# The bias of the up projection moved into the low-rank stack, and the low part of its rows made by one VectorE operation

### Which function is being tuned?

```python
def dequant4bit(q, scale):
    return (q.astype(jnp.float32) - 7.5) * jnp.repeat(scale, BLOCK, axis=1)
w_up = dequant4bit(w_up_q, w_up_scale).T
y1 = x1 @ w_up + b_up + x1 @ w_up_lora_a @ w_up_lora_b
x2 = jax.nn.relu(y1)
w_down = dequant4bit(w_down_q, w_down_scale).T
y2 = x2 @ w_down + b_down + x2 @ w_down_lora_a @ w_down_lora_b
x = x + y2
```

### What was edited?

The bias of the up rows is no longer added by ScalarE and VectorE. `upB` and `uS` grow from 96 to 128 rows. Rows 96 and 97 of the raw stack both hold the bias; after ScalarE has rounded them, SyncE loads a row of zeros over raw row 96, and GpSimd's subtraction, now over rows 64 to 127 instead of 32 rows, turns row 96 into minus the high part and row 97 into the low part, with -1 and 1 against them in `uS`. All four subtractions wait for that load (before: each for its own high part). In the loop GpSimd's subtraction is gone: VectorE takes max(PSUM, 0) minus the high part in one operation.

```diff
-        upB_raw = sb("upB_raw", [STACK, F], F32, e)
+        upB_raw = sb("upB_raw", [P, F], F32, e)
-        low_rows, last_rows = slice(2 * LR, 4 * LR), slice(4 * LR, 6 * LR)
+        last_rows, low_rows, bias_rows = slice(2 * LR, 4 * LR), slice(4 * LR, 6 * LR), slice(6 * LR, P)
+        bias_high = 6 * LR
...
             for j in range(EARLY, SLOTS):
                 load_step(j)
+            sp.wait_ge(lora_h, UP_B)
+            sp.dma_start(upB_raw[bias_high:bias_high + 1, :], no_row).then_inc(bias_in, 16)
...
             for i in range(UP_B):
-                at = slice(i * (F // UP_B), (i + 1) * (F // UP_B))
-                pool.wait_ge(lora_h, i + 1)
+                at, low_and_bias = slice(i * (F // UP_B), (i + 1) * (F // UP_B)), slice(low_rows.start, P)
+                pool.wait_ge(bias_in, 16)
                 pool.wait_ge(*((lora_l, i) if i else (q_rstd, TT)))
-                nc.gpsimd.tensor_tensor(upB[low_rows, at], upB_raw[low_rows, at], upB[low_rows, at].bitcast(F32), ALU.subtract).then_inc(lora_l, 1)
+                nc.gpsimd.tensor_tensor(upB[low_and_bias, at], upB_raw[low_and_bias, at], upB[low_and_bias, at].bitcast(F32),
+                                        ALU.subtract).then_inc(lora_l, 1)
...
             for j in range(HT):
-                pool.wait_ge(x2f_ready, j + 1)
-                if j >= X2:
-                    pool.wait_ge(down_ready, j - X2 + 1)
-                nc.gpsimd.tensor_tensor(x2[1][j % X2][:], x2f[j % 2][:], x2[0][j % X2][:].bitcast(F32), ALU.subtract).then_inc(x2l_ready, 1)
                 if 2 <= j and j + PREP - 2 < HT:
                     weight_low(j + PREP - 2)
...
+                if i == UP_A_ROUND:
+                    nc.scalar.activation(uS[bias_rows, :], cst[bias_rows, C_SIGN:C_SIGN + 1].to_broadcast([P - STACK, T]), ACT.Copy).then_inc(uh, 1)
...
-                nc.scalar.activation(x2[0][j % X2][:], up_bank[j % 3][:, 0:T], ACT.Relu, bias=ffn[:, C_BUP + j:C_BUP + j + 1]).then_inc(relu_ready, 1)
+                nc.scalar.activation(x2[0][j % X2][:], up_bank[j % 3][:, 0:T], ACT.Relu).then_inc(relu_ready, 1)
...
                 dve.wait_ge(relu_ready, j + 1)
-                if j >= 2:
-                    dve.wait_ge(x2l_ready, j - 1)
-                nc.vector.tensor_scalar(x2f[j % 2][:], up_bank[j % 3][:, 0:T], ffn[:, C_BUP + j:C_BUP + j + 1], 0.0, ALU.add, ALU.max).then_inc(x2f_ready, 1)
+                if j >= X2:
+                    dve.wait_ge(down_ready, j - X2 + 1)
+                nc.vector.scalar_tensor_tensor(out=x2[1][j % X2][:], in0=up_bank[j % 3][:, 0:T], scalar=0.0, in1=x2[0][j % X2][:].bitcast(F32),
+                                               op0=ALU.max, op1=ALU.subtract).then_inc(x2l_ready, 1)
...
                 if j >= 3:
                     pe.wait_ge(relu_ready, j - 2)
-                    pe.wait_ge(x2f_ready, j - 2)
+                    pe.wait_ge(x2l_ready, j - 2)
...
+    sign = np.where(lane == 6 * LR, -1.0, np.where(lane == 6 * LR + 1, 1.0, 0.0)).astype(np.float32)[:, None]
...
-        "up_b": np.tile(up_b, (2 * COPIES, 1)),
+        "up_b": np.concatenate([np.tile(up_b, (2 * COPIES, 1)), np.repeat(b_up, 2, 0), np.zeros((P - STACK - 2, F), np.float32)], 0),
+        "no_row": np.zeros((1, F), np.float32),
```

More of the change, by code:

```diff
@@ L72 @@
 C_TAB, C_KVR, C_KVO, C_KVA, C_LANE, C_SLOT, C_BASE, N_INT = np.cumsum([0, NBLK, 1, 1, B, KT, 2, 1]).tolist()
-C_ID, C_SEL, C_ORD, C_INV, C_EIGHT, C_QS, C_KS, N_CST = np.cumsum([0, P, B, B, HALF, B, HD, HD]).tolist()
-C_BUP, C_UPA, C_DNA, C_BDN, N_FFN = np.cumsum([0, HT, KD * LR, HT * LR, D]).tolist()
+C_ID, C_SEL, C_ORD, C_INV, C_EIGHT, C_SIGN, C_QS, C_KS, N_CST = np.cumsum([0, P, B, B, HALF, B, 1, HD, HD]).tolist()
+C_UPA, C_DNA, C_BDN, N_FFN = np.cumsum([0, KD * LR, HT * LR, D]).tolist()
 def two_pi_parts():
@@ L88, in two_pi_parts, with build @@
     return parts + [float(np.float32(rest))]
-def build(nc, ints, own_pages, csts, masks_in, xT, x_rows, x_own, wq, wkv, wo, kv_rows, w_steps, s_up_in, s_dn_in, ffn_in, up_b, dn_b, out):
+def build(nc, ints, own_pages, csts, masks_in, xT, x_rows, x_own, wq, wkv, wo, kv_rows, w_steps, s_up_in, s_dn_in, ffn_in, up_b, no_row, dn_b, out):
     keep = ExitStack()
@@ L108, in build @@
         e = ExitStack()
-        upB_raw = sb("upB_raw", [STACK, F], F32, e)
+        upB_raw = sb("upB_raw", [P, F], F32, e)
         e.close()
         x2 = [[sb(f"x2{p}{i}", [P, T], F32R) for i in range(X2)] for p in "HL"]
-        x2f = [sb(f"x2f{i}", [P, T]) for i in range(2)]
         xo = sb("xo", [P, TT, D])
@@ L115, in build @@
         dnA = sb("dnA", [P, HT, STACK], F32R)
-        uS, vS = sb("uS", [STACK, T], F32R), sb("vS", [STACK, T], F32R)
+        uS, vS = sb("uS", [P, T], F32R), sb("vS", [STACK, T], F32R)
         dnB_raw, dnB = sb("dnB_raw", [STACK, D]), sb("dnB", [STACK, D], F32R)
-        upB = sb("upB", [STACK, F], F32R)
+        upB = sb("upB", [P, F], F32R)
         s_up, s_dn = sb("s_up", [P, F]), sb("s_dn", [P, D])
@@ L234, in build @@
         full, high, low_up, low_dn = sem("full"), sem("high"), sem("low_up"), sem("low_dn")
-        up_ready, relu_ready, x2f_ready, x2l_ready, down_ready = [
-            sem(n) for n in ("up_ready", "relu_ready", "x2f_ready", "x2l_ready", "down_ready")]
+        up_ready, relu_ready, x2l_ready, down_ready = [sem(n) for n in ("up_ready", "relu_ready", "x2l_ready", "down_ready")]
+        bias_in = sem("bias_in")
         lora_v_ready, lora_vh, lora_vl, acc_ready = [sem(n) for n in ("lora_v_ready", "lora_vh", "lora_vl", "acc_ready")]
@@ L631, in _ @@
             act.wait_ge(u_ready, 1)
-            nc.scalar.activation(uS[:], u_bank[0:STACK, 0:T], ACT.Copy).then_inc(uh, 1)
+            nc.scalar.activation(uS[0:STACK, :], u_bank[0:STACK, 0:T], ACT.Copy).then_inc(uh, 1)
             weight_high(PREP - 1, 0)
@@ L981, in _ @@
             dequantise(PREP - 1, 0)
-            dve.wait_ge(uh, 1)
+            dve.wait_ge(uh, 2)
             nc.vector.tensor_tensor(uS[last_rows, :], u_bank[last_rows, 0:T], uS[last_rows, :].bitcast(F32), ALU.subtract).then_inc(ul, 1)
@@ L1269, in constants @@
     order = [T * b + SHIFT for b in range(B)]
-    csts = [np.eye(P, dtype=np.float32), sel.astype(np.float32), every(order), every(inv), every(range(B))]
+    csts = [np.eye(P, dtype=np.float32), sel.astype(np.float32), every(order), every(inv), every(range(B)), sign]
     j = np.arange(KQ * P)
@@ L1303 @@
     up_b = hidden_tiles(get("L0_ffn_w_up_lora_b").T).transpose(2, 1, 0).reshape(LR, F)
+    b_up = hidden_tiles(get("L0_ffn_b_up")).transpose(2, 1, 0).reshape(1, F)
     wo = width_tiles(get("L0_cond_Wo")).transpose(2, 1, 0).reshape(D, D)
@@ L1315 @@
         "s_dn_in": np.repeat(get("L0_ffn_w_down_scale").T, P // NB, 0),
-        "ffn_in": np.concatenate([hidden_tiles(get("L0_ffn_b_up")).reshape(P, HT), width_tiles(get("L0_ffn_w_up_lora_a")).reshape(P, -1),
+        "ffn_in": np.concatenate([width_tiles(get("L0_ffn_w_up_lora_a")).reshape(P, -1),
                                   hidden_tiles(get("L0_ffn_w_down_lora_a")).reshape(P, -1), everywhere(get("L0_ffn_b_down"))], 1),
-        "up_b": np.tile(up_b, (2 * COPIES, 1)),
+        "up_b": np.concatenate([np.tile(up_b, (2 * COPIES, 1)), np.repeat(b_up, 2, 0), np.zeros((P - STACK - 2, F), np.float32)], 0),
+        "no_row": np.zeros((1, F), np.float32),
         "dn_b": np.tile(get("L0_ffn_w_down_lora_b"), (2 * COPIES, 1)),
@@ L1328 @@
     nc = _bacc.Bacc("TRN2", target_bir_lowering=False, num_devices=1)
-    order = ["ints", "own_pages", "csts", "masks_in", "xT", "x_rows", "x_own", "wq", "wkv", "wo", "kv_rows", "w_steps", "s_up_in", "s_dn_in", "ffn_in", "up_b", "dn_b"]
+    order = ["ints", "own_pages", "csts", "masks_in", "xT", "x_rows", "x_own", "wq", "wkv", "wo", "kv_rows", "w_steps", "s_up_in", "s_dn_in", "ffn_in", "up_b", "no_row", "dn_b"]
     args = [nc.dram_tensor(n, per_core[0][n].shape, mybir.dt.from_np(per_core[0][n].dtype), kind="ExternalInput").ap() for n in order]
```

### Where does the old version spend its time?

The page is one execution under the profiler, slowest core; times in us unless marked ns, Lnnn a source line. Parts: engine busy times, 40 slices in busy tenths (PEclk is TensorE's granted clock), DMA queues, the critical chain, the costliest instruction groups (busy, mean ns, idle before and its releaser), DMA issues.

```text
span 147.1 us, 2238 instructions; the slowest of 8 cores (143.3 to 147.1 us)
## 1 busy us (share of the span) xinstructions
PE 124.7 (85%) x724; PEld 99.3 (67%) x724; DVE 114.8 (78%) x252; ACT 72.4 (49%) x206; POOL 89.6 (61%) x85
## 2 busy tenths in 40 slices
PE   6508929998999999999776999989998887868991
PEld 6404325885766887878665999877777775757880
DVE  0649708699989477989799579999999999998132
ACT  4002207899385889696862564444444334432110
POOL 2303660399996048659895067777777797979400
PEclk9955996999999999999999999999999999999999
DMA  4998898089999003999300000444444400000004
GB/s 101 178 240 311 49 84 266 31 219 261 295 302 354 12 0 96 284 270 383 121 2 0 0 0 4 123 163 143 143 143 147 143 0 0 0 0 0 4 0 145
DMA packets 5596, 18.45 MB, mean 125 GB/s; under 512 B 656, under 2 KB 1296, under 8 KB 5232
## 3 DMA queue, kind: packets, MB, share of 16 engines
q1 hardware_dynamic: 4816, 16.44, 36.3%
q0 software_dynamic: 480, 1.57, 7.1%
q10 hardware_dynamic: 288, 0.29, 0.8%
HBM read 17.77 MB, written 0.52 MB: 124 GB/s over the span
## 4 chain that ended last, share of the span: by engine, by line
PE 37%; POOL 24%; DVE 14%; DMA 11%; issue 9%; ACT 1%; ACTq 0%; DVEq 0%; POOLq 0%
PE bank L1008 23%; POOL low L441 13%; POOL x2L L457 8%; DMA xg<-x_rows,id_i 6%; DMA own<-own_pages 5%; PE bank L1143 5%; PE bank L1127 4%; DVE full L942 3%; DVE low L947 2%; PE bank L1028 2%; PE bank L1044 2%; POOL rstd L362 1%; POOL xo L464 1%; DVE found L680 1%; PE bank L1035 1%
## 5 line engine op out<-in xcount | busy, mean ns | idle before, releaser
L594 ACT ACTIVATE high<-full 128x512 fp32r<-128x512 f32 x32 | 19.9, 631 | 28.4 <-DVE full L942 28.4
L441 POOL TENSOR_TENSOR low<-full,high 128x512 fp32r<-128x512 f32 x16 | 26.5, 1658 | 7.1 <-ACT high L594 7.0
L457 POOL TENSOR_TENSOR x2L<-x2f,x2H 128x256 fp32r<-128x256 f32 x16 | 17.3, 1089 | 10.9 <-DVE x2f L989 10.9
L1008 PE MATMUL bank<-x1H,high 128*128 128x256 f32 x64 | 19.2, 301 | 5.4 <-POOL low L441 5.4
L942 DVE SCALAR_TENSOR_TENSOR full<-int,s_dn 128x512 f32<-128x512 int32 x16 | 22.9, 1432 | 0.0
L1008 PEld LDWEIGHTS bank<-x1H,high 128*128 128x128 f32 x64 | 12.0, 188 | 10.2 <-POOL low L441 10.1
L942 DVE SCALAR_TENSOR_TENSOR full<-int,s_up 128x512 f32<-128x512 int32 x16 | 18.0, 1127 | 0.0
L1008 PE MATMUL bank<-x1H,low 128*128 128x256 f32 x64 | 18.0, 281 | 0.0
L1008 PE MATMUL bank<-x1L,high 128*128 128x256 f32 x64 | 17.9, 280 | 0.0
L947 DVE TENSOR_TENSOR low<-full,high 128x512 fp32r<-128x512 f32 x16 | 14.8, 922 | 0.0
L577 ACT ACTIVATE sm<-sm,shift,rstd 128x384 f32<-128x384 f32 x16 | 11.3, 703 | 6.4 <-DVE shift L906 6.4
(11 more groups left out here) (179 smaller groups left out, 323.7 us busy)
## 6 DMA issues: line engine op xcount, KB each, us to landing
int<-w_steps SPq DMA_DIRECT2D x16, 512.0 KB, 9.6
wq_raw<-wq SPq DMA_DIRECT2D x2, 512.0 KB, 10.2
wkv_raw<-wkv SPq DMA_DIRECT2D x2, 512.0 KB, 11.7
s_up<-s_up_in SPq DMA_DIRECT2D x1, 1024.0 KB, 12.5
wo_raw<-wo SPq DMA_DIRECT2D x1, 1024.0 KB, 7.1
upB_raw<-up_b SPq DMA_DIRECT2D x1, 768.0 KB, 9.4
xT_raw<-xT SPq DMA_DIRECT2D x1, 512.0 KB, 7.9
xo<-x_own SPq DMA_DIRECT2D x1, 512.0 KB, 15.8
```

What stands on the lines that cost most here:

```text
L441: nc.gpsimd.tensor_tensor(low_w, full_w, high_w.bitcast(F32), ALU.subtract).then_inc(low_up, 1)
L457: nc.gpsimd.tensor_tensor(x2[1][j % X2][:], x2f[j % 2][:], x2[0][j % X2][:].bitcast(F32), ALU.subtract).then_inc(x2l_ready, 1)
L594: nc.scalar.activation(half_of(slots[j % SLOTS][HIGH], half), half_of(slots[j % SLOTS][FULL], half), ACT.Copy).then_inc(high, 1)
L1008: mm = nc.tensor.matmul(dst, w, m, start=(first and i == 0), stop=(last and i == len(pairs) - 1))
```

### What were the times without the change?

| what | us |
|---|---|
| median of 3 runs | 149.12 (147.86 to 149.24) |
| profiled execution, time and span of its slowest core | 148.86 and 147.1 |
| GpSimd begins the low part of `upB`, ends that of `wo` | 55.7, 72.4 |
| GpSimd's low parts of `upA` and `dnA` | 0.6 and 2.1 |
| last high part of `upB` done on ScalarE | 60.4 |
| `wo` load and six weight loads issued | 55.4 to 61.6 |
| output projection begins on TensorE | 74.5 |
| feed-forward part begins on TensorE | 83.2 |
| the step-by-step pattern of the loop | about 95 to 135 |

### What happened to the run time?

Run time went up by 1.6%.

| | median us | ratio to the kernel before (95% interval) |
|---|---|---|
| before, in the same job | 148.86 | |
| after | 150.42 (149.36 to 151.43) | 1.0159 (1.0095 to 1.0223) |

By the ratio the kernel became 1.6% slower; the medians differ by 1.56 us. The ratio leaves out executions in a second, slower state of the chip, and so it is not the quotient of the medians. The profiled execution took 150.28 us, with a span of 148.4 us on the slowest core (before: 148.86 and 147.1).

A forecast was written before the change was run, and what follows sets the result against it. The prediction took TensorE's step, about 3.2 us, to bound the changed loop, and the late zero row to delay the work ahead of it. Plus 9.5, minus 7.5, about 2 us slower: 151.0 us, range 146.0 to 154.5.

The forecast's parts named there:

- The row lands near 72 us: Ahead of the loop: the zero row, issued after upB's high parts (60.4 us) behind wo and six weight loads, lands near 72.
- GpSimd's list of low parts starts there: Ahead of the loop: GpSimd makes upB, upA, dnA, woL in 13.7 us; woL ends near 86 us, projection 11 later.
- a queue's transfers land in the order of their issue: SyncE's queue: the row waits behind loads that keep the transfer engines busy until about 71.2 us.
- Some 2.2 us of later waits are hidden: After the output projection's late start: 2.2 us of waits vanish, leaving 8.5 to 9 of the 11 us.
- the fallen clock takes back 1 us: After TensorE's long idle time before the projection: its clock probably falls to half, costing 1 us more.
- VectorE and GpSimd hold each other up: Feed-forward loop, 3.83 us a step: VectorE's scaling of a down tile reads 1.77 us instead of 0.68 alone.
- both fit under TensorE's step: Feed-forward loop: without GpSimd's 1.11 us operation, VectorE and GpSimd fit under TensorE's step, taken as about 3.2 us.
- The late start costs 9.5 us: Ahead of the loop: 11 us of projection delay, less 2.2 hidden, plus 1 for the clock, given as plus 9.5 us.
- the loop gives back 7.5 us: Feed-forward loop: most of TensorE's idle time, 5.0 us matmul and 9.3 us weight-load in 40 us, returns: about 7.5 us.
- The way to the other side: Row overtakes the loads, lands near 64 us; projection 2 us late, time 143.5 us; faster by over 1% given 0.27.

### Why was the prediction right, and where it was not?

The forecast was 151.0 us, about 2 us more than before; 150.42 us were measured, 1.6 us more than the 148.86 us of the kernel before. The main cause is the late load of one row of zeros, which costs more than the shorter loop gives back. Undoing the loop's part and keeping the late row gave 157.29 us against 148.52 for the kernel before in the same series, 8.8 us slower; leaving out the row and its wait, and with them the up bias, gave 141.45 us, 7.1 us faster. The difference of the two is 1.7 us. That it meets the measured 1.6 us so closely is partly luck: the executions behind these medians spread by 1.3 to 4.4 us, and by the ratios the parts are plus 6.5% and minus 4.0%, each to about 1%, which leaves 2.5% where the whole is 1.6%.

- **The row lands near 72 us, and GpSimd's list of low parts starts there.** It landed at 71.2 us. GpSimd then needed 13.9 us to the end of the output weights (forecast 13.7), and the output projection began at 85.3 us, 10.8 us later than before (forecast 11).
- **The reason for the late landing: a queue's transfers land in the order of their issue.** This step was only partly right. Ahead of the six weight loads of 512 KB in the same queue, at nearly the same moment, the row took 3.7 us instead of 12.1, and the kernel 142.64 us; so it is the loads that delay it. The order in the queue is only a part of that: sent from ScalarE's queue, where it stood behind none of the loads, the row still took 9.0 us, and the kernel 146.77 us. These are the slowest cores. Over all eight, the median from the row's issue to GpSimd's start was 10.4 us behind the loads, 6.1 us beside them in the other queue and 2.2 us ahead of them: some 4 us for the order, and as much for the loads' running at the same time. Nor did the row land strictly in its turn: on seven of the eight cores of the changed kernel it landed before the last of the loads issued ahead of it (on the slowest at 71.2 us, the last load at 72.7). What decides when the row begins to move beside the loads stays open; sent from ScalarE's queue, it began on the slowest core 8.0 us after its issue and then took 0.31 us. The Trainium skill says in "DMA: Bandwidth & Descriptors", section "Queues, rings and completion order", that a transfer engine takes turns between queues packet by packet. The trace agrees in that the row from ScalarE's queue landed ahead of at least three of the six loads on every core, though GpSimd got it only 4.7 to 9.0 us after its issue.
- **Some 2.2 us of later waits are hidden, and the fallen clock takes back 1 us.** From the projection's start to the first feed-forward matmul it took 8.75 us before (74.49 to 83.24) and 7.62 us after (85.27 to 92.89): 1.1 us net. The granted clock read 0.55 in the idle stretch from 74 to 85 us and 0.50, the lower of its two levels, as the projection began; of the projection's first 12 matmuls one started every 0.21 us instead of every 0.12, 1.1 us more in all. So the feed-forward part began 9.65 us later; the forecast had 9.5.
- **VectorE and GpSimd hold each other up, and without GpSimd's subtraction both fit under TensorE's step, which is about 3.2 us.** The step went from 3.83 to about 3.15 us, and in 40 us of the loop TensorE's weight loads wait 0.5 us instead of 9.3. They only just fit: VectorE is still never idle, and its step is 3.18 us. With a subtraction of the same size put back on GpSimd, whose result nothing reads, the step was 3.73 us and the time 155.79 us; with the old subtraction and its chain of waits put back it was 3.77 us. So it is GpSimd's operation itself, not the chain of waits through its result, that made nearly all of the step's extra length. The Trainium skill, "SBUF — State Buffer", section "SBUF: two separate sides", describes a pair of ports that one of the two engines holds for a whole instruction. The trace agrees: VectorE's subtraction that overlaps GpSimd's reads 1.72 us and ends 0.56 us after it, where the scalings beside it, not overlapped, read 0.68.
- **The late start costs 9.5 us, the loop gives back 7.5 us.** The late row alone cost 8.8 us. The loop gave 7.1 us with the row left out, and 6.9 us with the late row kept (157.29 - 150.42). Both terms were a little too large, and their errors cancel in the sum.
- **The way to the other side: the row lands near 64 us and the time is 143.5 us.** With the row sent ahead of the loads it landed at 62.1 us, and the time was 142.64 us. The projection then began 2.7 us later than before (77.2 against 74.5; forecast 2), with TensorE idle for 5.3 us and at the lower clock after it.

### What carries over to other kernels?

A transfer of a few KB that an engine waits for has to be judged by what is in flight when it is issued, not by its size: 8 KB landed after 3.7 us ahead of 3 MB of loads, after 12.1 us behind them, and after 9.0 us beside them from another queue, on the slowest core each time. Such a wait is better read on all cores: their medians were 2.2, 10.4 and 6.1 us up to the start of the engine that waits. Where an engine works through a list in fixed order, a wait at the head of the list delays everything behind it, here the output weights, which had nothing to do with the bias. When two engines slow each other on SBUF, moving a short operation to an operation that the busier one already makes can shorten both: VectorE's new operation takes 0.41 us, the one it replaces took 0.47, and GpSimd's 1.11 us went away.

### What did the runs show that was not expected?

- A queue of its own brought the small row only 2 to 3 us on the slowest core, and about 4 us in the median of the eight, while the transfer engines were 96% busy. Nearly all of the 9.0 us that remained passed before the row's packet began to move.
- The loop is now a near tie. By the rows, VectorE's scaling of an up tile (from 106.05 us), ScalarE's rounding of it (from 106.76), GpSimd's `low` (107.47 to 108.75) and VectorE's `low`, which ends 0.56 us later and is followed by the next scaling, make a ring of 3.18 us without slack. TensorE's steps read 3.14 to 3.19 us for the most part. A faster TensorE alone would gain little here; this is argued from these rows and not shown by a run.
- The held-up operation changed its place with the order of the work: before, the scaling of a down tile read 1.77 us and 0.68 after; VectorE's `low` read 0.68 us (median from 100 to 130 us) before and 1.72 after. The longer of such rows says which operation met GpSimd's, not which one is slow.
- With a subtraction put back on GpSimd whose result nothing reads, the first steps of the loop still took 3.15 us and most of the later ones 3.73. That tiles made ahead hid the longer step for a while is the likely reason, and was not tested.
